# Where GpSimd fills the last layer's constants, and who adds the products of its second pixel half

**Trace summary.** The page is one execution under the profiler, slowest core; times in us unless marked ns, Lnnn a source line. Parts: engine busy times, 40 slices in busy tenths (PEclk is TensorE's granted clock), DMA queues, the critical chain, the costliest instruction groups (busy, mean ns, idle before and its releaser), DMA issues.

```text
span 106.1 us, 3045 instructions
## 1 busy us (share of the span) xinstructions
PE 91.9 (87%) x1268; PEld 65.7 (62%) x1268; DVE 70.5 (66%) x187; ACT 48.4 (46%) x96; POOL 33.8 (32%) x43
## 2 busy tenths in 40 slices
PE   5999995796496999829997799999999999989770
PEld 2355642585375777527783399987999964357640
DVE  5656974239999997496753445556455567997751
ACT  5655812308989997705742996000000004580320
POOL 3001907900000799899910000000000003267530
PEclk9999999999999999999999999999999999999999
DMA  2899999999200000000000000000000000000001
GB/s 73 239 337 393 195 189 198 197 187 202 70 3 6 0 0 3 6 0 0 0 0 6 0 0 6 0 6 0 6 0 6 0 0 9 0 0 0 0 6 49
DMA packets 4589, 6.35 MB, mean 60 GB/s; under 512 B 512, under 2 KB 3840, under 8 KB 4576
## 3 DMA queue, kind: packets, MB, share of 16 engines
q1 hardware_dynamic: 4576, 6.16, 25.2%
HBM read 6.03 MB, written 0.13 MB: 58 GB/s over the span
## 4 chain that ended last, share of the span: by engine, by line
PE 66%; DVE 17%; issue 5%; ACT 4%; DMA 4%; POOL 2%; SPq 1%; DVEq 0%; ACTq 0%
PE ps L1047 23%; PE ps L967 13%; DVE st L666 8%; PE ps L978 7%; PE ps L860 5%; DMA taps<-in_taps 4%; PE ps L840 3%; PE ps L919 2%; PE ps L1157 2%; PE ps L1150 2%; DVE hats L643 1%; PE ps L904 1%; PE ps L1060 1%; PE ps L871 1%; DVE st L563 1%
## 5 line engine op out<-in xcount | busy, mean ns | idle before, releaser
L666 DVE TENSOR_TENSOR st<-hats 128x1024 f32<-128x1024 f32 (+1 forms) x21 | 22.5, 1125 | 2.1 <-PE ps L967 2.1
L967 PE MATMUL ps<-ident,st 128*128 128x128 f32 x144 | 17.9, 276 | 4.6 <-issue 2.4
L967 PEld LDWEIGHTS ps<-ident,st 128*128 128x128 f32 x144 | 15.6, 141 | 8.1 <-issue 4.9
L507 ACT ACTIVATE s<-ps 128x512 f32<-128x512 f32 x33 | 17.3, 601 | 6.9 <-PE ps L967 6.7
L840 PE MATMUL ps<-zeros 128*128 128x512 bf16 x49 | 13.3, 426 | 1.9 <-DVE zeros L576 1.2
L439 ACT ACTIVATE std<-mv,par 128x1 f32<-128x1 f32 x4 | 1.2, 294 | 27.3 <-DVE mv L564 27.3
L1047 PE MATMUL ps<-yt,wband 128*64 128x96 f32 (+1 forms) x240 | 12.3, 259 | 0.5 <-DVE yt L700 0.5
L1047 PE MATMUL ps<-ytb,wband 128*64 128x96 f32 (+1 forms) x240 | 12.2, 259 | 0.1
L1047 PEld LDWEIGHTS ps<-yt,wband 128*64 128x64 f32 x240 | 11.4, 136 | 1.5 <-issue 0.7
L1047 PEld LDWEIGHTS ps<-ytb,wband 128*64 128x64 f32 x240 | 11.3, 136 | 0.9 <-DVE ytb L715 0.2
L406 POOL COPY g3x<-g3p 128x32 f32<-128x32 f32 x1 | 0.3, 253 | 35.8 <-DVE g3p L573 35.8
(11 more groups left out here) (178 smaller groups left out, 126.9 us busy)
## 6 DMA issues: line engine op xcount, KB each, us to landing
wband<-in_wb SPq DMA_DIRECT2D x4, 720.0 KB, 15.6
wa<-in_wa SPq DMA_DIRECT2D x1, 576.0 KB, 7.6
taps<-in_taps SPq DMA_DIRECT2D x1, 560.0 KB, 5.6
taps<-in_taps SPq DMA_DIRECT2D x1, 448.0 KB, 3.9
wa<-in_wa SPq DMA_DIRECT2D x1, 324.0 KB, 5.7
wc<-in_wc SPq DMA_DIRECT2D x1, 256.0 KB, 14.8
cst<-in_cst SPq DMA_DIRECT2D x1, 242.0 KB, 5.8
sel<-in_sel SPq DMA_DIRECT2D x1, 192.0 KB, 4.2
```

The lines of the kernel that those rows point to most:

```text
L507: a.activation(s[:, k % 2, kb, 2 * pair:2 * pair + 2, :], ps[:, turn_bank(e), :], ACT.Copy).then_inc(drained_a, 1)
L666: v.tensor_tensor(st[:, k % 2, half, low:low + count, :].rearrange("p b (y x) -> p b y x", x=W), view(hats[:, half, k, low, 0:1], (16, cou ...
L967: last = t.transpose(ps[:, turn_bank(e), HW * i + P * half:HW * i + P * half + P], st[:, k % 2, half, 2 * pair + i, P * kb:P * kb + P], id ...
```

**Starting point.**

- time, median of 2 runs: 109.18 us (108.2 to 110.16)
- the profiled execution's own time: 107.91 us
- its span: 106.1 us
- granted TensorE clock, mean: 1.0
- busy PE, DVE, ACT, POOL: 91.9, 70.5, 48.4, 33.8 us
- chain that ended last, by engine: PE 66%, DVE 17%, issue 5%, ACT 4%, DMA 4%, POOL 2%

**Computes.**

```python
# layer 2: bilinear sampling at 9 taps, then a 1x1 mix per tap
sampled = bilinear_gather(x, py, px)
out = jnp.einsum('bckhw,ock->bohw', sampled, w.reshape(w.shape[0], Cs, K))
...
# layer 4
counts = lax.stop_gradient(_df_counts(x))            # Laplacian of the channel mean
patches = _unfold3x3_reflect(x).reshape(B, C, K2, P)
cn = xc / jnp.maximum(jnp.linalg.norm(xc, axis=1, keepdims=True), EPS_NORM)
pn = patches / jnp.maximum(jnp.linalg.norm(patches, axis=1, keepdims=True), EPS_NORM)
sim = jnp.einsum('bcp,bckp->bkp', cn, pn)
order = jnp.argsort(-sim, axis=1)
top_sim = jnp.take_along_axis(sim, order, axis=1)
mask = jnp.arange(K2)[None, :, None] < kvals
wts = jnp.exp(top_sim) * mask
wts = wts / jnp.sum(wts, axis=1, keepdims=True)
pat_sorted = jnp.take_along_axis(patches, order[:, None, :, :], axis=2)
out = jnp.einsum('bckp,bkp->bcp', pat_sorted, wts).reshape(B, C, H, W)
enhanced = out + _group_norm(x, gn_weight, gn_bias)
h = jax.nn.relu(jnp.einsum('oi,bihw->bohw', w1, enhanced) + b1[None, :, None, None])
ffn = jnp.einsum('oi,bihw->bohw', w2, h) + b2[None, :, None, None]
return enhanced + ffn
```

**Change tried.** GpSimd's product of tap 6 and its doubling of `wband` come ahead of the fills, and the fills no longer wait for the turn of tap 2. The fourth string of dummy matmuls, between layers 3 and 4, has 12 of them and not 13. In the last layer VectorE makes both additions of `sumt` for the second pixel half, of which GpSimd made the first; TensorE turns the reciprocals ahead of the first half's sums, adds the second half's sums ahead of the first half's `hidden` on the enhanced image, and does `outputs(0)` after the second half's `hidden`.

```diff
--- before.py
+++ after.py
@@ -70,7 +70,7 @@
 
 
 
-WARM = (9, 17, 9, 13, 1)
+WARM = (9, 17, 9, 12, 1)
 
 
 SHIFT_BANK = 3
@@ -374,7 +374,15 @@
                     view(hats[:, half, k, 0, 0:1], (16, B), (1, H), (0, W)),
                     view(hats[:, half, k, B, 0:1], (16, B), (0, H), (1, W)), ALU.mult).then_inc(prod_g, 1)
 
-            g.wait_ge(turned, 12)
+            for k, half in sorted(POOL_UNITS):
+                multiply(k, half)
+            g.wait_ge(band_loaded, 64)
+            g.wait_ge(prod_g, len(POOL_UNITS))
+            for n in range(EARLY_STEPS):
+                g.tensor_scalar(wband[:, n, :, :], wband[:, n, :, :], 2.0, None, ALU.mult).then_inc(early_doubled, 1)
+            g.wait_ge(early_doubled, EARLY_STEPS)
+
+
             g.memset(sim[:, LINES * KB:], 0.0).then_inc(fills_ready, 1)
             step(g.memset(norm32[:, :], 0.0))
             g.tensor_copy(norm32[:, 0:B], cst[:, C_NORM:C_NORM + B]).then_inc(fills_ready, 1)
@@ -393,13 +401,6 @@
                                 ALU.add).then_inc(lapw_ready, 1)
                 g.wait_ge(lapw_ready, n + 1)
 
-            for k, half in sorted(POOL_UNITS):
-                multiply(k, half)
-            g.wait_ge(band_loaded, 64)
-            g.wait_ge(prod_g, len(POOL_UNITS))
-            for n in range(EARLY_STEPS):
-                g.tensor_scalar(wband[:, n, :, :], wband[:, n, :, :], 2.0, None, ALU.mult).then_inc(early_doubled, 1)
-            g.wait_ge(early_doubled, EARLY_STEPS)
 
 
             g.wait_ge(g3_ready, 1)
@@ -422,10 +423,9 @@
             g.wait_ge(gnout_ready, 1)
             g.tensor_tensor(xg[:, :], x3[:, :], gnout[:, :], ALU.add).then_inc(g_step, 1)
             own[0] += 1
-            for half in range(2):
-                g.wait_ge(p3_ready, 2 * half + 1)
-                g.tensor_tensor(sumt[:, half, :, :], prodt[:, half, 0:TRIO, :], prodt[:, half, TRIO:2 * TRIO, :],
-                                ALU.add).then_inc(sum_g, 1)
+            g.wait_ge(p3_ready, 1)
+            g.tensor_tensor(sumt[:, 0, :, :], prodt[:, 0, 0:TRIO, :], prodt[:, 0, TRIO:2 * TRIO, :],
+                            ALU.add).then_inc(sum_g, 1)
             g.wait_ge(g_step, own[0])
             for n, pixels in enumerate(HALVES):
                 g.wait_ge(enh_ready, n + 1)
@@ -821,15 +821,16 @@
                 v.scalar_tensor_tensor(out=y[:, HALVES[n]], in0=ps[:, Y_BANKS[n], 0:P], scalar=par[:, FFN_B2:FFN_B2 + 1],
                                        in1=xe[:, HALVES[n]], op0=ALU.add, op1=ALU.add).then_inc(y_ready, 1)
 
+            v.wait_ge(p3_ready, 4)
+            v.tensor_tensor(sumt[:, 1, :, :], prodt[:, 1, 0:TRIO, :], prodt[:, 1, TRIO:2 * TRIO, :], ALU.add).then_inc(sum_v, 1)
+            v.wait_ge(sum_v, 1)
+            v.tensor_tensor(sumt[:, 1, :, :], sumt[:, 1, :, :], prodt[:, 1, 2 * TRIO:KNN, :], ALU.add).then_inc(sum_v, 1)
             v.wait_ge(rb_ready, 1)
             scaled(0)
-            v.wait_ge(sum_g, 2)
-            v.wait_ge(p3_ready, 4)
-            v.tensor_tensor(sumt[:, 1, :, :], sumt[:, 1, :, :], prodt[:, 1, 2 * TRIO:KNN, :], ALU.add).then_inc(sum_v, 1)
+            scaled(1)
             hidden_out(0)
-            scaled(1)
+            hidden_out(1)
             result(0)
-            hidden_out(1)
             result(1)
 
         @block.tensor
@@ -1179,22 +1180,22 @@
             t.wait_ge(p3_ready, 2)
             for k in range(2 * TRIO, KNN):
                 add_turned(0, prodt[:, 0, k, :], first=(k == 2 * TRIO))
-            t.wait_ge(sum_g, 1)
-            add_sums(0, False)
             t.wait_ge(rdenx_ready, 1)
             for half in range(2):
                 last = t.transpose(ps[:, SCALE_BANK, P * half:P * half + P], rdenx[:, half, :], ident[:, :])
             last.then_inc(r_spread, 1)
+            t.wait_ge(sum_g, 1)
+            add_sums(0, False)
             t.wait_ge(p3_ready, 3)
             t.wait_ge(rb_ready, 1)
             hidden(1, gnout, True)
+            t.wait_ge(sum_v, 2)
+            add_sums(1, True)
             t.wait_ge(enh_ready, 1)
             hidden(0, enh, False).then_inc(h_done, 1)
-            t.wait_ge(sum_v, 1)
-            add_sums(1, True)
-            outputs(0)
             t.wait_ge(enh_ready, 2)
             hidden(1, enh, False).then_inc(h_done, 1)
+            outputs(0)
             outputs(1)
 
 
```

**Forecast.** The prediction took TensorE to set the pace in the second layer's sampling, and also counted the kernel's last microseconds. Its terms, 2.35 + 0.15 + 0.3 - 0.2 = 2.6 us off 109.18, gave 106.5 us, between 104.9 and 108.1.

**Outcome.** Change in run time: -2.0%.

The changed kernel takes 106.08 us (median of 11 runs, 105.83 to 106.48); the kernel before, timed beside it, takes 109.31 us (median of 10 runs, 107.97 to 110.27). The ratio is 0.9804, 95% interval 0.978 to 0.9827: faster by about 2%, and whether by more or less than 2% can't be told, as the interval has 2% inside it. The runs of the kernel before lie in two groups, near 108.2 and 110.1 us, as do those of the second experiment, and every ratio here is taken over the lower group alone, so this one stands for 2.1 us of 108.2, while the medians are 3.2 us apart. The profiled execution after took 106.46 us, with a span of 104.3 us at a granted clock of 1.0.

A forecast was written before the change was run, and what follows sets the result against it.

The forecast's parts named there:

- The stall of 2.35 us: Second layer's sampling: TensorE's idle before turning tap 6 goes once GpSimd's product starts near 41.0; 2.35 us off.
- The moved fills: Fills beside the last tap, norm and first band steps may slow VectorE on the path; 0.2 us charged.
- One dummy matmul fewer: Thirteen dummies take 2.91 us of the chain; one fewer saves at most 0.22 us, counted as 0.15.
- The last layer's new order: Kernel's end: VectorE's two adds give sums at 100.65, against 100.84; with FFN's first output moved, 0.3 us saved.
- The strongest way to the other side: Taps 7 and 8: doubling and fills slow four products about 0.95 us each; 3.8 us return, time 110.4 us.
- The sum, 2.6 us off 109.18: Whole kernel: 2.35 + 0.15 + 0.3 - 0.2 = 2.6 us off 109.18.
- The chance of 0.68 for over 2%: Whole kernel: chance 0.68 of faster by over 2%, beside 0.29 within 2% and 0.03 slower.

The follow-up runs named there:

- the second experiment: Only the last layer's part changed against the kernel before, with fills and 13 dummies as before: 109.34 us, ratio 1.0007.

**Why the prediction was right, and where it missed.**

**The main cause.** The change is faster because GpSimd's half of tap 6's products no longer comes late. In the kernel before it started 3.26 us after VectorE's half, since GpSimd was still building constants for the last layer, and TensorE stood 2.36 us. With GpSimd's order changed alone the kernel took 106.15 us, a ratio of 0.9821, where the whole change has 0.9804. With the last layer's part changed alone the ratio was 1.0007, and the 2.36 us still stood in the trace. With the constants still ahead of the product but built early, the 2.36 us were gone too (107.07 us, a ratio of 0.9894).

- *The stall of 2.35 us goes.* Right. From TensorE's turn of tap 2 to the end of the sampling the profile gained 2.40 us. That GpSimd's product would start beside VectorE's and end a microsecond ahead of need was nearly right: it ended 0.70 us ahead.
- *The moved fills (the constants for the last layer) cost 0.2 us beside VectorE's work.* Right in size: 0.15 us, nearly all of it in one addition of VectorE that took 0.56 us beside a fill, and 0.42 us where no fill ran beside it.
- *One dummy matmul fewer saves 0.15 us.* Wrong. The step that failed read the chain of waits, where 13 dummies stood with 2.91 us, as if they set the start of what follows. What set it was ScalarE's copy of the normed image: the matmul behind the dummies starts 0.14 us after that copy, in the kernel before (89.54 and 89.68), in the changed one (87.91 and 88.05), and in the changed one with the thirteenth dummy put back (87.33 and 87.47), which took 106.02 us. The term is 0.
- *The last layer's new order saves 0.3 us.* The mechanism was right and the size was off: 0.20 us, in the profile of the whole change and in that of this part alone. From the end of the second half's products VectorE needs 1.20 us for its two adds (97.83 to 99.03); before, 1.38 us passed (99.46 to 100.84), as GpSimd's add ended at 100.07 and VectorE, which got the reciprocals at 100.05, scaled the first half and then made its add. (Two adds of 0.55 us from 99.46 make 100.56 and not the 100.65 that the sum named; with the gaps between the instructions 1.20 us, as measured, lead to 100.66.) The further 0.1 us, for the first half's FFN output moved out of the way, wasn't there: that output had cost nothing. It ended at 102.18, and the hidden matmuls behind it began at 102.22, 0.35 us after the start of the scaling that they wait for (101.87); in the changed kernel it is again 0.35 us (100.04 and 100.39). From the start of the sums to the last `y` it is 2.89 us in both. The first half's store leaves 0.8 us later in the stage (3.68 us against 2.87 from the end of the products to its `y`), and the stretch behind the last `y` is 0.03 us longer, which is no more than the rounding of the span.
- *The strongest way to the other side: the products of taps 7 and 8 slowed as much as beside GpSimd's product, and 3.8 us come back.* It didn't happen: beside the doubling of `wband` the two products of tap 7 took 2.67 us, not 4.23. The trace of the kernel before had this already: there the two products of tap 8 took 2.66 us beside the doubling (from 49.71).
- *The sum, 2.6 us off 109.18.* The profiles give 2.43 us by the stretches, the timed ratio 2.1 us of 108.2. The larger miss is the base: 109.18 was the middle of two runs, 108.2 and 110.16 us, and the ratio is taken against 108.2. The sum makes 106.6 us (106.5 was forecast), 0.5 above the measured 106.08: the base was 1.0 too high and the gain 0.5 too large, and that the two errors go against each other is luck. The chance of 0.68 for over 2% is neither borne out nor refuted: the ratio of 0.9804 has an interval from 0.978 to 0.9827. The profile of the changed kernel reached the turn of tap 2 0.63 us later than the one before; that shift isn't of the change, as the run with GpSimd's order alone had 0.08 us of it. It arose in the first layer's first four matmuls, which ended at 6.61 us and not at 5.97 (in the profile with the constants built early too, at 6.61). What slows them is open, and the 0.3 us between the profiles' sum and the timed ratio are also open.

**What to carry to other kernels.**

An engine that is busy for 32% of the span can still set the pace: look at each of its instructions that another engine waits for, and at what stands ahead of it in its own program. Work with no early reader goes behind such an instruction; building it still earlier also freed the product here, but cost 0.94 us where it met VectorE's critical work. Where two things release an instruction at nearly the same time, as GpSimd's add and the reciprocals did here, moving one alone should gain little; no run here tried it. A string of dummy matmuls in the chain of waits is a bound only if nothing else releases the next matmul at nearly the same time; compare that matmul's start with the end of its inputs before a dummy is counted as time.

**What the runs showed of the hardware.**

In the sampling, GpSimd's product and its copy of a few constants, which both read SBUF, waited while VectorE worked on two inputs from SBUF. The copy, of 128x4, took 2.80 us in the kernel before, and 0.19 us in the changed one and in the run with the constants built early. In the timeline of the kernel before it stands so:

```profile
35.25 0.13 POOL L379 MEMSET norm<- 128x32 f32 x1
...
35.45 2.80 POOL L380 COPY norm<-cst 128x4 f32<-128x4 f32 x1
35.85 1.22 DVE L666 TENSOR_TENSOR st<-hats 128x1024 f32<-128x1024 f32 x1
...
36.98 1.22 DVE L666 TENSOR_TENSOR st<-hats 128x1024 f32<-128x1024 f32 x1
```

It ends at 38.25, 0.05 us after the second product. The memset ahead of it, which reads nothing, took 0.13 us, as in the changed kernel. In all the fills took 8.97 us in the kernel before (35.20 to 44.17), 4.20 us in the changed kernel (51.70 to 55.90): the same instructions, 4.8 us longer beside VectorE's products.

GpSimd's product shows the same. In the kernel before VectorE's two products of tap 7 lay around it, in the same timeline:

```profile
43.88 1.37 DVE L666 TENSOR_TENSOR st<-hats 128x1024 f32<-128x1024 f32 x1 [1.57 <-PE ps L967]
...
45.17 2.94 DVE L666 TENSOR_TENSOR st<-hats 128x1024 f32<-128x1024 f32 x1
```

GpSimd's product ended at 47.03, 1.78 us after the first of them (45.25), and in the changed kernel at 44.64, 1.79 us after the end of VectorE's product (42.85), which had started 0.07 us ahead of it and kept its 1.23 us. The second product, begun at 45.17 while GpSimd's ran, took 2.94 us for 1.22. So the product's span of 2.8 to 2.95 us holds about 1.8 us of work behind its neighbour's.

The Trainium skill, page "SBUF — State Buffer", section "Who interferes with whom", has it that a VectorE instruction with two SBUF inputs contends with a GpSimd instruction that reads SBUF and not with one that only writes it, and that the order of issue decides which of the two is blocked. That the product and the copy were held and the memset wasn't agrees (1.78 us, 2.80 us and 0.13 us above), and so does the order for the two products that started 0.07 us apart. For the copy the order doesn't agree: it began 0.40 us ahead of VectorE's product of 35.85, while VectorE's instruction of line 643 ran, and still ended behind the product after that one. Beside GpSimd's doubling the effect is far smaller than a full block: in the changed kernel VectorE's two products of tap 7 took 2.67 us beside it, and two took 2.36 us in the same profile while GpSimd was idle (from 33.61). For both of these the measurement decides.
